# Second feed-forward product for two tiles of tokens in turns instead of one tile after the other

### What is the reference?

```python
def ffn(x, W0, bias0, W1, bias1):             # x: 2048 tokens x 512, W0: 2048 x 512, W1: 512 x 2048
    X = x.reshape(-1, 512).astype(float16)
    D = gelu(X.astype(float32) @ W0.T + bias0).astype(float16)      # first product
    return (D.astype(float32) @ W1.T + bias1).astype(float16)       # second product

x = x + tanh(g_xattn) * attention(layernorm(x), ctx, ctx)    # 16 heads, 4 groups of keys, causal, rope
x = x + tanh(g_ffn) * ffn(layernorm(x), ...)
```

### What does the change do?

The second product of a group is cut by pairs of tiles and eighths of the 16 chunks, no longer by tiles and quarters. For each chunk and each half of W1, the matmul of the pair's first tile (bank 0) is followed by that of its second tile (bank 1), so both tiles are summed at the end of eight units. The number of matmuls and of units stays. VectorE rounds both banks at the end of the stage (`round_tiles`), and adds both to their residual rows later (`finish`): in the stages with attention after `copy_probs` and `widen` of the next stage, ahead of `normalise` and `mask_and_max`. TensorE waits for a rounded bank ahead of the first matmul of each tile of the second pair, and for the GELU of the group's last two chunks ahead of the first matmuls of the first pair.

```diff
-UNITS = FC + TILES * TILES
+EIGHTHS = 8
+UNITS = FC + TILES // 2 * EIGHTHS
...
-    return n // UNITS, m // TILES, m % TILES
+    return n // UNITS, m // EIGHTHS, m % EIGHTHS
...
+            def finished(place):
+                unit = second_unit(place)
+                if not unit or unit[2] < EIGHTHS - 1:
+                    return ()
+                return [TILES * unit[0] + 2 * unit[1] + t for t in range(2)]
+
+            def round_tiles(place):
+                for j in finished(place):
+                    dve.wait_ge(tile_summed, j + 1)
+                    after(dve, out_ready, j - 1)
+                    if j == 0:
+                        dve.wait_ge(bias_landed, 32)
+                    nc.vector.tensor_tensor(ffn16[:, j % 2, :], ps_ffn[j % 2][:, :], bias1[:, :], ALU.add)\
+                        .then_inc(ffn_rounded, 1)
+
             def finish(place):
-                unit = second_unit(place)
-                if not unit or unit[2] < TILES - 1:
-                    return
-                j = TILES * unit[0] + unit[1]
-                dve.wait_ge(tile_summed, j + 1)
...
-                dve.wait_ge(ffn_rounded, j + 1)
-                row = x_ring[:, j % X_RING, :]
-                nc.vector.scalar_tensor_tensor(row, ffn16[:, j % 2, :], tanh_gates[:, 1:2], row, ALU.mult, ALU.add)\
-                    .then_inc(out_ready, 1)
+                for j in finished(place):
+                    dve.wait_ge(ffn_rounded, j + 1)
+                    row = x_ring[:, j % X_RING, :]
+                    nc.vector.scalar_tensor_tensor(row, ffn16[:, j % 2, :], tanh_gates[:, 1:2], row, ALU.mult, ALU.add)\
+                        .then_inc(out_ready, 1)
...
                     copy_probs(s - 1, 3)
                     widen(place)
-                finish(place)
+                finish(place - 1)
                 if s + 1 < SEQS:
                     normalise(s + 1)
                 if s < SEQS:
@@
                 if s == EARLY:
                     widen(place)
-                finish(place + 1)
...
                 widen(place + 2)
-                finish(place + 2)
                 normalise_x2(s - 1)
                 for p in range(3, PLACES):
                     widen(place + p)
-                    finish(place + p)
...
+                round_tiles(place + PLACES - 1)
+            finish(PLACES * (SEQS + 1) - 1)
             for place in range(PLACES * (SEQS + 1), LAST_PLACE):
                 widen(place)
+                round_tiles(place)
                 finish(place)
...
-            def second_product(group, t, quarter):
-                if quarter == 0:
-                    if t < 2:
-                        pe.wait_ge(hidden_rounded, FC * (group + 1) - 1 + t)
-                    else:
-                        pe.wait_ge(ffn_rounded, TILES * group + t - 1)
-                chunks = range(quarter * FC // TILES, (quarter + 1) * FC // TILES)
-                for f in chunks:
-                    if t == 0:
+            def second_product(group, pair, eighth):
+                for f in range(2 * eighth, 2 * eighth + 2):
+                    if pair == 0:
                         pe.wait_ge(hidden_ready, FC * group + f + 1)
                         if group == 0:
                             pe.wait_ge(w1_split, f + 1)
                     for half in range(2):
-                        last = nc.tensor.matmul(ps_ffn[t % 2][:, :], hidden[:, f, t * P:(t + 1) * P],
...
-                if quarter == TILES - 1:
-                    last.then_inc(tile_summed, 1)
+                        for t in range(2):
+                            if f == 0 and half == 0 and pair == 0:
+                                pe.wait_ge(hidden_rounded, FC * (group + 1) - 1 + t)
+                            elif f == 0 and half == 0:
+                                pe.wait_ge(ffn_rounded, TILES * group + 1 + t)
+                            tile = 2 * pair + t
+                            last = nc.tensor.matmul(ps_ffn[t][:, :], hidden[:, f, tile * P:(tile + 1) * P],
+                                                    w_split[:, f, half * D:(half + 1) * D],
+                                                    start=(f == 0 and half == 0), stop=(f == FC - 1 and half == 1))
+                            if f == FC - 1 and half == 1:
+                                last.then_inc(tile_summed, 1)
```

More of the change, by code:

```diff
@@ L600, in widen @@
                 nc.vector.tensor_copy(hidden[:, f, :], hidden16[:, n % H16_RING, :]).then_inc(hidden_ready, 1)
-            def finish(place):
-                unit = second_unit(place)
-                if not unit or unit[2] < TILES - 1:
-                    return
-                j = TILES * unit[0] + unit[1]
-                dve.wait_ge(tile_summed, j + 1)
[L608 to L611, removed]
-                dve.wait_ge(ffn_rounded, j + 1)
-                row = x_ring[:, j % X_RING, :]
-                nc.vector.scalar_tensor_tensor(row, ffn16[:, j % 2, :], tanh_gates[:, 1:2], row, ALU.mult, ALU.add)\
-                    .then_inc(out_ready, 1)
+            def finished(place):
[11 more added lines that the diff above has]
+                        .then_inc(ffn_rounded, 1)
+            def finish(place):
+                for j in finished(place):
[3 more added lines that the diff above has]
+                        .then_inc(out_ready, 1)
             moments(0)
@@ L840, in second_product @@
                     for half in range(2):
-                        last = nc.tensor.matmul(ps_ffn[t % 2][:, :], hidden[:, f, t * P:(t + 1) * P],
-                                                w_split[:, f, half * D:(half + 1) * D],
-                                                start=(f == 0 and half == 0), stop=(f == FC - 1 and half == 1))
-                if quarter == TILES - 1:
-                    last.then_inc(tile_summed, 1)
+                        for t in range(2):
[9 more added lines that the diff above has]
+                                last.then_inc(tile_summed, 1)
             def unit(place):
```

### What did one profiled run look like?

How to read it: one execution, slowest core, us unless ns; L and a number is a source line. 1 busy time by engine, 2 the same in 40 slices (tenths; PEclk the granted TensorE clock), 3 DMA queues, 4 the chain that set the end, 5 groups by cost and what they waited for, 6 DMA issues and landing times.

```text
span 442.0 us, 7131 instructions
## 1 busy us (share of the span) xinstructions
PE 405.0 (92%) x2284; PEld 291.4 (66%) x2284; DVE 247.1 (56%) x945; ACT 217.2 (49%) x708; POOL 177.0 (40%) x185
## 2 busy tenths in 40 slices
PE   6489888899993989999999999999999999999996
PEld 2356545758572567776758686857677777888884
DVE  5787889756936747566483837484645333222111
ACT  2676867664842515276675625194857311233000
POOL 4667878654742924426081707162430400000000
PEclk9599999999998899999999999999999999999998
DMA  6995234451205011134737021036543000484001
GB/s 197 334 344 211 73 140 173 155 211 52 91 1 176 16 55 54 50 106 145 236 106 229 2 78 32 24 120 198 185 158 128 25 24 24 153 281 163 24 24 47
DMA packets 28212, 53.51 MB, mean 121 GB/s; under 512 B 3088, under 2 KB 13456, under 8 KB 28048
## 3 DMA queue, kind: packets, MB, share of 16 engines
q1 hardware_dynamic: 27456, 52.97, 36.1%
q10 hardware_dynamic: 720, 0.10, 0.1%
HBM read 40.48 MB, written 12.58 MB: 120 GB/s over the span
## 4 chain that ended last, share of the span: by engine, by line
PE 65%; ACT 14%; DVE 9%; POOL 4%; issue 4%; DMA 2%; SPq 0%; DVEq 0%; POOLq 0%
PE bank L841 27%; PE bank L824 22%; ACT probs L410 8%; PE bank L787 7%; PE bank L744 4%; ACT L440 3%; DVE w_split L580 2%; ACT hidden L436 2%; PE bank L762 2%; PE bank L777 2%; DVE w_split L585 1%; PE bank L721 1%; POOL probs L339 1%; DVE probs_t L548 1%; DMA ctx_ring<-in_ctx 1%
## 5 line engine op out<-in xcount | busy, mean ns | idle before, releaser
L841 PE MATMUL bank<-w_split,hidden 128*128 128x512 f32 x512 | 129.8, 405 | 1.6 <-DVE w_split L585 1.6
L841 PEld LDWEIGHTS bank<-w_split,hidden 128*128 128x128 f32 x512 | 94.3, 188 | 31.4 <-issue 11.1
L410 ACT ACTIVATE probs<-probs,minus_max 128x128 f32<-128x128 f32 x224 | 86.5, 388 | 30.1 <-DVE minus_max L531 30.1
L824 PE MATMUL bank<-x_t,w_ring 128*128 128x512 f32 x384 | 93.1, 398 | 3.3 <-ACT hidden L436 3.3
L824 PEld LDWEIGHTS bank<-x_t,w_ring 128*128 128x128 f32 x384 | 71.2, 188 | 24.5 <-issue 5.3
L436 ACT ACTIVATE hidden<-bank,bias 128x512 f16<-128x512 f32 x64 | 43.2, 685 | 66.2 <-PE bank L824 66.2
L339 POOL TENSOR_TENSOR probs<-probs,inv_sum 128x512 f32<-128x512 f32 x56 | 59.7, 1087 | 29.2 <-DVE inv_sum L541 29.0
L600 DVE CAST hidden<-hidden 128x512 fp32r<-128x512 f16 x64 | 31.5, 501 | 71.4 <-ACT hidden L436 71.3
L328 POOL TENSOR_TENSOR qk_cos<-qk_normed,rope_cos 128x640 f32<-128x640 f32 x15 | 23.3, 1554 | 110.5 <-DVE qk_normed L520 110.5
L787 PE MATMUL bank<-w_out,mixed_t 128*128 128x512 f32 x128 | 58.4, 599 | 4.7 <-DVE mixed_t L554 4.5
L531 DVE CUSTOM_DVE_ANT_0 probs<-bank,causal 128x128 f32<-128x128 f32 x224 | 49.3, 286 | 10.4 <-PE bank L762 10.4
(11 more groups left out here) (70 smaller groups left out, 465.5 us busy)
## 6 DMA issues: line engine op xcount, KB each, us to landing
w_ring<-w_split_out SPq DMA_DIRECT2D x48, 512.0 KB, 4.3
w_raw<-in_w_t SPq DMA_DIRECT2D x32, 256.0 KB, 5.2
w_split_out<-w_split SPq DMA_DIRECT2D x16, 512.0 KB, 3.4
x_ring<-in_x SPq DMA_DIRECT2D x16, 256.0 KB, 3.5
out<-x_ring SPq DMA_DIRECT2D x16, 256.0 KB, 2.0
ctx_ring<-in_ctx SPq DMA_DIRECT2D x16, 64.0 KB, 4.1
w_out<-in_w_out_t SPq DMA_DIRECT2D x1, 1024.0 KB, 7.5
norm_w<-in_q_norm_w SPq DMA_DIRECT2D x1, 256.0 KB, 3.9
```

The source lines that it names most:

```text
L410: nc.scalar.activation(row, row, ACT.Exp, bias=minus_max[:, h:h + 1], scale=-1.0, accum_out=prob_sum[:, h:h + 1]).then_inc(exped, 1)
L824: last = nc.tensor.matmul(ps_ffn[f % 2][:, :], halves[:, cols], x_t[:, k, :], start=(k == 0 and half == 0), stop=(k == KC - 1 and half == 1))
L841: last = nc.tensor.matmul(ps_ffn[t % 2][:, :], hidden[:, f, t * P:(t + 1) * P], w_split[:, f, half * D:(half + 1) * D], start=(f == 0 and ...
```

### What were the times without the change?

| | before |
|---|---|
| time, median of 3 runs | 445.58 us (445.27 to 445.69) |
| profiled execution | 443.96 us, span 442.0 us |
| PE busy | 405.0 us, 92% |
| DVE busy | 247.1 us, 56% |
| ACT busy | 217.2 us, 49% |
| POOL busy | 177.0 us, 40% |
| mean granted TensorE clock | 0.978 |
| second product L841 | 512 matmuls, 129.8 us busy, 1.6 us idle before them |
| chain that ended last | PE 65%, ACT 14%, DVE 9%, POOL 4%, issue 4% |

### Did it help?

Run time went up by 0.63%.

The changed kernel takes 447.92 us (median of 5 runs, 447.66 to 449.04) against 445.58 us (443.58 to 446.25) before: ratio 1.0063, 95% interval 1.0036 to 1.009. It is slower, by less than a hundredth and by less than the forecast 450.9 us, and the median lies 0.4 us under the stated range.

The account below looks back on a forecast made before the run. The prediction took TensorE to bound the second product, with the change acting through waits at its edges: -1.6 + 3.0 + 3.6 + 0.3 = +5.3 us, so 450.9 us, range 448.3 to 453.0.

Parts of the forecast that it names:

- the distance between the matmuls: Second product on TensorE: number and distance of matmuls stay, 0.234 us each, so the change acts through waits at its edges.
- The forecast's way to a faster kernel: Streaming the same W1 half twice shortens 512 matmuls by some 10 ns, 5 us; about 444.0 us; chance of faster 0.06.
- The wait in stage 7: Second product in stage 7: waits of 0.83 and 0.73 us for the split of W1 go, a gain of 1.6 us.
- Stages 9 and 13: Both additions ahead of the masks delay masks, exponentials and GELU by 1.5 us in each stage, 3.0 us in all.
- stages 8, 12 and 16: After a second product with another to follow, VectorE has about enough slack for both additions, 0.75 us each, before the scores.
- The last group: Last 60 us, no attention fills the edges: turn 0.7, GELU wait 0.7, between pairs 1.2, end 1.0, together 3.6 us.
- the turn to group 3: From group 2 to group 3: the first bank is rounded only after its last matmul, costing 0.7 us.
- the wait of the second bank for the last GELU: Start of group 3's second product: its second matmul waits for the last GELU, 0.7 us.
- the turn between the pairs: Second product of group 3, between its pairs: two roundings run in a row, 1.2 us.
- the end: After the last matmul: two roundings and two additions instead of one each, less one matmul, 1.0 us more.
- The fetches of W0: Later stores delay the fetches of W0 behind them in the queue, an estimated 0.3 us.

### Why the prediction had the direction right and the size too large

**The main cause.** The changed order is slower because it bunches the ends of tiles: both tiles of a pair end at once, and VectorE then has two roundings and two additions to do in a row. Where another engine waits behind them, or nothing else is there for TensorE, the doubled work is paid. In the traces that is 1.3 us in each of two stages with attention (9 and 13), 0.8 us at the turn to the last group and 2.9 us in that group, together 6.3 us; 2.3 us are gained in stage 7, where TensorE no longer waits for the split of W1 into its halves. The difference is 4.0 us. Moving the two additions to an idle stretch of VectorE brought the kernel from 447.84 to 445.41 us; the last group tile by tile again brought it to 446.06 us; with only the first group by pairs it took 442.06 us, against 443.89 us for the kernel before (24 runs beside these).

**No gain for TensorE itself.** The forecast took the distance between the matmuls as unchanged. That held: 24 matmuls take 5.61 us in the stages before and after, 0.234 us each, with the same half of W1 twice in a row or the same tokens twice in a row. The forecast's way to a faster kernel, 10 ns less per matmul, did not come about (its terms add up to 444.3 us, not to its 444.0). Each of the 512 matmuls has its own weight load in either order. The duration of one, 397 ns, is longer than the distance, as the end of one overlaps the start of the next. The Trainium skill ("TensorE: Matmul & The Clock Gate", "Step-by-step: what each phase is for") puts it so that the drain of one matmul overlaps the fill of the next; the trace agrees. That overlap is lost at each wait, which matters for the next point.

**The wait in stage 7: right, but undersized.** The forecast let TensorE's wait for the split of W1 go for 1.6 us, the idle time that the trace records before two matmuls (0.83 and 0.73 us). The stretch got 2.26 us shorter. Timeline of PE in stage 7 of the kernel before:

```profile
153.99 0.40 PE L799 MATMUL bank<-ident,x_normed 128*128 128x128 f16 x4
155.22 0.71 PE L841 MATMUL bank<-w_split,hidden 128*128 128x512 f32 x2 [0.83 <-DVE w_split L585]
156.66 3.78 PE L841 MATMUL bank<-w_split,hidden 128*128 128x512 f32 x14 [0.73 <-DVE w_split L585]
160.28 0.40 PE L799 MATMUL bank<-ident,x_normed 128*128 128x128 f16 x4
160.49 3.75 PE L841 MATMUL bank<-w_split,hidden 128*128 128x512 f32 x15
```

Where nothing has to be waited for, the next matmul starts 0.21 us after the first of four transposes (L799, 160.28 to 160.49). So chunk 12 of W1 was due at 154.20 and started at 155.22. Chunk 13 was due 0.55 us after it, at 155.77 (the changed kernel has 155.34 and 155.89 there), and started at 156.66. These are 1.0 and 0.9 us, more than the idle time, since the tail of the last matmul counts as busy. Chunks 14 and 15 (157.26 and 157.87) lost the remaining 0.3 us. They waited too, in gaps that the overlap of matmuls hides: the four splits ended at 155.07, 156.51, 157.12 and 157.72, and each chunk starts some 0.15 us after its own. With only the first group by pairs the piece took the same 15.53 us, and the kernel was faster than before by 1.8 us by the medians and 2.3 us by the ratio of all runs, so this term is shown.

**Stages 9 and 13: right in mechanism, a little too dear.** The forecast was that the two additions, put ahead of the masks, push back masks, exponentials and the GELU behind them by 1.5 us in each stage. It was 1.29 and 1.31 us: two additions in a row take 1.41 us, not twice 0.75, as they overlap. With the additions ahead of the widening, in idle time that is 1.88 us long, both stages were back at 24.07 and 24.06 us. That stages 8, 12 and 16 would swallow the additions was right: stage 8 takes 23.27 us in both traces, stages 10 to 12 together 71.2 us, and stage 16 up to the end of its last matmul 21.61 us.

**The last group: right.** At the turn to group 3 TensorE waits until the first of two banks that filled together is rounded: 0.7 us were forecast and 0.76 us found; it is absent where group 2 goes tile by tile. For the rest 2.9 us were forecast and 2.94 us found, which falls to 0.05 us with that group tile by tile. Its parts in the trace: the wait of the second bank for the last GELU 0.7 us (410.85 where 410.13 was due), the turn between the pairs 1.2 us (16.17 us from the second matmul of the one to that of the other, for 64 matmuls of 0.234 us), and 0.9 us at the end (two roundings and two additions take 2.61 us, one of each took 1.47 us, less the one matmul by which bank 0 is ahead). For the end the forecast had 1.0 us, although the terms it names, 0.70 and 0.75 us less one matmul, give 1.2 us. It doesn't say why it took less, so that it came close is in part luck; in the trace the instructions overlap.

**The fetches of W0: wrong.** The forecast had an estimated 0.3 us for fetches of W0, the weight of the first product, that stand behind later stores in the queue. They did not appear. The first product of group 3 takes 29.27 us in the changed kernel and 29.26 us with the last group tile by tile, both with the same later stores of group 2, and 29.21 us before.

**The sum.** The step that failed is the size of three terms: 0.7 us too little gain in stage 7, 0.4 us too much in stages 9 and 13, 0.3 us for the fetches. They all lean the same way, 1.4 us together. The last group and its turn cost 0.1 us over the forecast, which leaves 1.3 us: 5.3 us were forecast and 4.0 us found. The rest of the miss is the base: the kernel before was taken at 445.58 us, but over 24 runs its median is 443.89 us, while the changed kernel stayed at 447.84 us. The forecast 450.9 us is 3.0 us over the measured time, 1.3 of them from the terms and 1.7 from the base.

### What carries over to other kernels?

Where accumulations are interleaved over two banks, look first at where both end: in this kernel what the pair gave was only time for a late operand (W1), and it was wanted in one group of four. Work that an in-order engine may do later belongs in its idle time, not simply behind the next thing it has to wait for: one swapped pair of lines was worth 2.4 us. When reading idle time before pipelined matmuls as a gain, compare the start with the time when the matmul was due, since the record of idle time leaves out the lost overlap and the short waits inside it (0.7 us of 2.3 us here).

### What did the hardware show that was not expected?

The splits of W1 that TensorE waited for ran slower beside GpSimd. Timeline of DVE and POOL in the kernel before, four splits beside which GpSimd stands still and then stage 7:

```profile
108.51 2.49 DVE L585 TENSOR_TENSOR w_split<-w_raw,w_split 128x512 fp32r<-128x512 f32 x4
...
154.13 2.39 DVE L585 TENSOR_TENSOR w_split<-w_raw,w_split 128x512 fp32r<-128x512 f32 x2
...
154.48 1.49 POOL L339 TENSOR_TENSOR probs<-probs,inv_sum 128x512 f32<-128x512 f32 x1
...
157.04 0.68 DVE L585 TENSOR_TENSOR w_split<-w_raw,w_split 128x512 fp32r<-128x512 f32 x1
```

Two splits take 2.39 us while GpSimd multiplies the probabilities, though the last one, with GpSimd done, takes 0.68 us; four in a row with GpSimd standing still take 2.49 us. GpSimd's multiply takes 1.49 us there and 1.09 us on average over the kernel. Both read two tensors from SBUF. The ends lie as if the two engines took turns: multiply 154.52, split 155.07, multiply 155.97, split 156.51. The Trainium skill ("GPSIMD Engine Reference", "8. Key points") says that GpSimd shares its SBUF interfaces with VectorE and contends with its instructions that have two SBUF inputs; the trace agrees, though no run here took one of the two away at this place. The four splits of stage 7 took 3.59 us, so an estimated 1.1 us of the 2.3 us that the changed order gains there come from this. The wait can be had back by pairs in the first group alone, which is why the kernel with only that group by pairs (442.06 us) is faster than the kernel before (443.89 us).
